# A DLRM tower on one core: the first twelve tables picked from for two pairs of sample tiles at once, with 512 columns

## The chip, the core and the metric

The kernel runs on one core of a Trainium2 chip. The metric is the time of one execution on the device in microseconds; of three runs the median was 380.68 us (379.69 to 380.78). The profile is of one execution of its own. A core has TensorE (PE, with its weight loads PEld), VectorE (DVE), ScalarE (ACT), GpSimd (POOL) and SyncE (SP), which run their own streams of instructions and wait for each other at semaphores.

## The reference

For 2048 samples, 26 embedding tables are looked up, one row of 128 floats from each. With the sample's dense vector that is 27 features. All dot products between two features (351) and the dense vector go through a perceptron of three layers.

```python
e = jnp.stack([tbl_0[ids[:, 0]], ..., tbl_25[ids[:, 25]]], axis=1)
combined = jnp.concatenate([dense[:, None, :], e], axis=1)
interactions = jnp.einsum('bfd,bgd->bfg', combined, combined)
z = interactions[:, iu, ju]                 # triu_indices(27, k=1)
h = jnp.concatenate([z, dense], axis=1)
h = jnp.maximum(h @ W_top1 + b_top1, 0.0)   # 479 -> 512
h = jnp.maximum(h @ W_top2 + b_top2, 0.0)   # 512 -> 256
y = h @ W_top3                              # 256 -> 1
```

All is float32. Most tables have 1,000 to 12,500 rows, one has 125,000.

## The kernel before, in words

The samples go in 16 tiles of 128, two tiles to a **pair** (`TPP = 2`), so there are eight pairs, 0 to 7, of 256 samples (`CW = 256`). For each pair the 27 features are brought into the tile `xt` (feature dimension on the partitions, two halves for two pairs in flight). They come in three ways:

- **dense**: ScalarE copies the dense columns.
- **turn**: GpSimd gathers 128 rows of a table by indirect DMA into the tile `x` (L375), three or four tables to a group, and TensorE turns a group by transposing matmuls (L414). ScalarE copies the result to `xt` (L541). `x` holds five groups (`XR = 5`): GpSimd may start group n once turn n − 5 is done (L372). Pairs 0 and 1 have eight groups each with 14 tables for a tile (sizes 4, 4, 3, 3), the others eight of four. Groups count on through the pairs: 0 to 7 are pair 0's, 8 to 15 pair 1's, 16 is the first of pair 2.
- **pick**: twelve tables of 1,000 rows (ten, `OH`, for every pair, and two more, `EXTRA`, for pairs 0 and 1) lie in SBUF whole, 125 partitions by 8 rows. VectorE compares the pair's ids, broadcast to all partitions, with the row's number: eight compares of 256 columns give eight pieces of a one-hot matrix (L628). TensorE multiplies each piece with the table's high and low part (L400, 16 matmuls into the PSUM tile `ps_t`), ScalarE copies the sum into every 27th word of `xt` (L530). There is one set of one-hot pieces: the first four may be overwritten when half of the matmuls of the pick before are done, the last four when all are.

A table is split once: SP loads it (L300), ScalarE rounds it to the high part (L514), VectorE subtracts to get the low part (L636). The two extra tables lie in the room of W1, so W1 is loaded behind their last pick.

For each pair **dots** follow in eight steps of 32 small matmuls (L439), each step copied out by ScalarE or VectorE in turn to `zs`; SP stores it to a scratch in DRAM and loads it back with pairs of features on the partitions; VectorE splits it (**split**), and **mlp1**, **mlp2**, **mlp3** follow on TensorE.

The order is written out by hand, as one list that each engine reads its own part of. `first_features` (L74) is pair 0's part: a pick, the table after next, a turn now and then. `phase(u)` (L90) picks and turns for pair u + 1 while the dots of pair u run, one step of dots and one turn behind most of its picks; from phase 1 on mlp1 and mlp2 of pair u − 1 stand behind picks 6 and 8. W1 is split (`w1`, L571, L657, L660) in phase 0 behind pick 8. TensorE takes its work in this order without overtaking.

The few lines on which the order of the start hangs:

```python
if n >= XR:
    pool.wait_ge(tp_ready, place[("turn",) + groups[n - XR]] + 1)      # GpSimd, L372
...
if k % H == 0:
    pe.wait_ge(tp_moved, last_of[u, k // H] + 1)                       # TensorE, dots
```

The first holds a gather behind the turn five groups before; the second holds a pair's dots until all its features of that tile have been moved to `xt`.

Of the kernel before, what the change touches and what calls it, by code (L numbers as in the profile page):

```python
# [12 lines left out]
P = 128  # L13
# [5 lines left out]
EXTRA_OF = [2, 2]  # L19
EARLY = len(EXTRA_OF)  # L20
# [28 lines left out]


def extras(v):

    return EXTRA_OF[v] if v < EARLY else 0


def picks_of(v):

    return list(range(OH, OH + extras(v))) + list(range(OH)) if v else list(range(OH + extras(v)))
# [14 lines left out]

def first_features():  # L74
# [3 lines left out]
    picks = picks_of(0)  # L78
    done = 0
    for k in picks:  # L80
        works.append(("pick", 0, k))
        if k + 2 < OH + EXTRA:
            works.append(("table", k + 2))
        n = max(0, (k - 1) * len(turns) // (len(picks) - 2))
        works += turns[done:n]
        done = max(done, n)
    return works + turns[done:]


def phase(u, pairs):  # L90
# [4 lines left out]
    picks = [("pick", v, k) for k in picks_of(v)]  # L95
    turns = [("turn", v, tl, j) for tl in range(TPP) for j in range(len(groups_of(v)))]
# [5 lines left out]
    if u:  # L102
        between[4].append(("split", u - 1))
        between[6].append(("mlp1", u - 1))
        if not last:
            between[8].append(("mlp2", u - 1))
# [5 lines left out]
    if not u:  # L112
        between[8].append(("w1",))
    works = [("dense", v)]
    while len(picks) > OH:
        works.append(picks.pop(0))
# [12 lines left out]
def dlrm_tower(nc, dense, dense_cols, ids, ids_rows, ids_rows_extra, gathered, picked, w1_pairs, w1_dense, b1, w2, b2, w3, z_dram,  # L129
# [17 lines left out]
    for u in range(NP - 1):  # L147
        program += phase(u, NP)
# [3 lines left out]
    inflow = [work for work in program if work[0] in ("pick", "turn")]  # L152
    place = {work: n for n, work in enumerate(inflow)}
    picks = [work for work in inflow if work[0] == "pick"]
    pick_place = {work: n for n, work in enumerate(picks)}
    last_of = {}
    for n, work in enumerate(inflow):
        for tl in range(TPP):
            if work[0] == "pick" or work[2] == tl:
                last_of[work[1], tl] = n  # L160
# [7 lines left out]
    with ExitStack() as ctx:  # L168
# [59 lines left out]
        ids_extra = [h12[:, EXTRA * v:EXTRA * (v + 1)].rearrange("p k n -> p (k n)").bitcast(I32) for v in range(EARLY)]  # L228
# [19 lines left out]
        ids_extra_loaded = sem("ids_extra_loaded")  # L248
# [48 lines left out]
        def _(sp):  # L297
# [33 lines left out]
            for k in range(OH + EXTRA):  # L331
                load_table(k)
# [53 lines left out]
        def _(pe):  # L386
            def pick(v, k):
# [3 lines left out]
                if n >= 2:  # L391
                    pe.wait_ge(tp_moved, n - 1)
# [379 lines left out]
```

## Time and profile before

| | |
|---|---|
| median of three runs | 380.68 us |
| profiled execution, whole time | 381.26 us |
| its span | 379.4 us |
| PE busy | 340.6 us (90%) |
| DVE busy | 259.0 us (68%) |
| POOL busy | 241.5 us (64%) |
| ACT busy | 145.1 us (38%) |
| all 640 + 32 compares on DVE (L628) | 198.7 + 10.2 us |
| 248 gathers on POOL (L375) | 239.5 us busy, 84.5 us idle just before them |

The span is what the trace covers; what lies around it, 1.8 us, is the same execution's start and end. A share of busy time over the whole span hides stages: the first 40th of the span has almost no TensorE work, and in the stage up to 53 us VectorE is never idle, while later it often is. GpSimd's 84.5 us of idle time just before gathers come almost all from 0.3 us between two of them, which count as time in which it waited for nothing that the profile shows; its time for a gather is thus 1.25 us rather than 0.97.

### The profile page before, as it was taken

What the parts mean: (1) busy time and instruction counts of PE and PEld (TensorE: products, weight loads), DVE (VectorE), ACT (ScalarE), POOL (GpSimd) and SP (SyncE); (2) the same over time, 40 slices, a digit from 0 to 9 for tenths busy, and PEclk for the clock granted to TensorE, in tenths of its full rate; (3) what the DMA queues carried; (4) which work ended last, traced back from release to release, by engine and by line L of the source; (5) the groups of instructions that cost most, each with busy time, mean ns of one, the idle gap of its engine ahead of it and who ended that gap; (6) DMA issues with size and microseconds to landing.
All of it is one profiled execution on the core that took longest, in us unless ns stands there. A gap on an engine that the chain in (4) does not pass through costs nothing.

```text
span 379.4 us, 13779 instructions
## 1 busy us (share of the span) xinstructions
PE 340.6 (90%) x5960; PEld 309.3 (82%) x5960; DVE 259.0 (68%) x767; ACT 145.1 (38%) x259; POOL 241.5 (64%) x258
## 2 busy tenths in 40 slices
PE   0657678998899999999999999999999999999996
PEld 0556567987798998898889998899889988898984
DVE  2799998787879367945878468945785577933320
ACT  2344534334433344423433344333433334324322
POOL 3777777777777777777677777776777777200010
DMA  8999734363626245532636254623544264303500
GB/s 225 292 265 265 186 120 109 102 163 87 156 78 161 74 137 112 139 77 70 166 80 155 76 147 97 160 70 107 134 103 125 69 172 91 70 2 61 88 27 0
DMA packets 67541, 45.71 MB, mean 120 GB/s; under 512 B 52031, under 2 KB 59215, under 8 KB 67482
## 3 DMA queue, kind: packets, MB, share of 16 engines
q1 hardware_dynamic: 54156, 16.05, 20.0%
q0 software_dynamic: 8016, 16.33, 16.7%
q10 hardware_dynamic: 5310, 12.45, 10.2%
q8 instruction: 47, 0.77, 0.8%
q14 instruction: 12, 0.10, 0.1%
HBM read 39.05 MB, written 5.76 MB: 118 GB/s over the span
## 4 chain that ended last, share of the span: by engine, by line
PE 78%; DVE 12%; issue 5%; ACT 2%; DMA 2%; ACTq 0%; DVEq 0%
PE ps_t L400 38%; PE ps_m L460 12%; PE ps_g L439 12%; DVE onehot L628 10%; PE ps_m L473 7%; PE ps_t L414 5%; DMA ids_b<-in_ids_rows 2%; PE ps_g L434 2%; PE ps_m L481 1%; ACT xt L530 1%; DVE table_lo L636 1%; ACT w_hi L571 0%; DVE zt_lo L684 0%; DVE zt_hi L679 0%; ACT table_hi L514 0%
## 5 line engine op out<-in xcount | busy, mean ns | idle before, releaser
L375 POOL DMA_INDIRECT x<-in_tbl,idx x248 | 239.5, 966 | 84.5 <-issue 70.4
L628 DVE TENSOR_SCALAR onehot<-ids_b,row_id 125x256 fp32r<-125x256 int32 x640 | 198.7, 381 | 87.5 <-PE ps_t L400 81.7
L400 PE MATMUL ps_t<-onehot,table_lo 125*128 125x256 f32 x640 | 165.4, 296 | 28.0 <-DVE onehot L628 13.9
L400 PE MATMUL ps_t<-onehot,table_hi 125*128 125x256 f32 x640 | 156.1, 282 | 0.6 <-issue 0.6
L400 PEld LDWEIGHTS ps_t<-onehot,table_lo 125*128 125x128 f32 x640 | 121.3, 190 | 39.7 <-issue 19.2
L400 PEld LDWEIGHTS ps_t<-onehot,table_hi 125*128 125x128 f32 x640 | 121.7, 190 | 0.1
L530 ACT COPY xt<-ps_t 128x256 f32<-128x256 f32 x84 | 57.1, 680 | 140.9 <-PE ps_t L400 138.6
L439 PE MATMUL ps_g<-xt 128*27 128x27 f32 x3584 | 52.6, 193 | 3.8 <-issue 1.5
L439 PEld LDWEIGHTS ps_g<-xt 128*27 128x27 f32 x3584 | 41.9, 104 | 16.6 <-issue 14.6
L541 ACT COPY xt<-ps_t 128x512 f32<-128x512 f32 (+1 forms) x64 | 46.7, 730 | 0.0
L414 PE MATMUL ps_t<-ident,x 128*128 128x128 f32 x248 | 37.6, 272 | 0.0
L473 PE MATMUL ps_m<-h,w_sb 128*128 128x256 f32 x128 | 29.2, 381 | 0.1
L414 PEld LDWEIGHTS ps_t<-ident,x 128*128 128x128 f32 x248 | 28.8, 140 | 0.0
L460 PE MATMUL ps_m<-zt_hi,w_lo 117*128 117x256 f32 x96 | 27.1, 282 | 0.0
L460 PE MATMUL ps_m<-zt_hi,w_hi 117*128 117x256 f32 x96 | 27.1, 282 | 0.0
L473 PEld LDWEIGHTS ps_m<-h,w_sb 128*128 128x128 f32 x128 | 23.7, 190 | 4.1 <-ACT h L579 1.1
L460 PE MATMUL ps_m<-zt_lo,w_hi 117*128 117x256 f32 x96 | 27.0, 281 | 0.0
L579 ACT ACTIVATE h<-ps_m,b_sb 128x256 f32<-128x256 f32 x32 | 15.2, 475 | 29.5 <-PE ps_m L460 29.5
L383 POOL DMA_DIRECT2D arrived<-z_scratch x2 | 1.2, 626 | 35.2 <-DMA z_scratch<-xt 35.2
L556 ACT COPY zs<-ps_g 128x216 f32<-128x216 f32 x28 | 9.5, 339 | 24.2 <-PE ps_g L439 22.4
L460 PEld LDWEIGHTS ps_m<-zt_lo,w_hi 117*128 117x128 f32 x96 | 18.2, 190 | 0.0
L460 PEld LDWEIGHTS ps_m<-zt_hi,w_lo 117*128 117x128 f32 x96 | 18.2, 189 | 0.0
(50 smaller groups left out, 213.4 us busy)
## 6 DMA issues: line engine op xcount, KB each, us to landing
ids_b<-in_ids_rows ACTq DMA_DIRECT2D x16, 640.0 KB
arrived<-in_tbl SPq DMA_DIRECT2D x12, 448.0 KB
z_scratch<-zs SPq DMA_DIRECT2D x56, 87.8 KB
x<-in_tbl,idx POOLq DMA_INDIRECT x248
arrived<-z_scratch SPq DMA_DIRECT2D x32, 58.5 KB
dn<-in_dense_cols ACTq DMA_DIRECT2D x8, 128.0 KB, 2.2
arrived<-z_scratch SPq DMA_DIRECT2D x15, 52.0 KB
arrived<-in_w_pairs SPq DMA_DIRECT2D x1, 702.0 KB
```

The lines of the kernel that those rows point to most:

```text
L375: pool.indirect_dma_start(x[:, n % XR, i, :], None, table, bass.IndirectOffsetOnAxis(ap=idx[:, v * TPP + tl, f:f + 1], axis=0))\
L400: mm = nc.tensor.matmul(ps_t[:, n % 2, 0:CW], tables[k][part][:, c * D:(c + 1) * D], onehot[0:VP, c, :], start=(c == 0 and part == 1), sto ...
L414: mm = nc.tensor.transpose(ps_t[:, n % 2, i * P:(i + 1) * P], x[:, g % XR, i, :], ident[:])
L434: mm = nc.tensor.matmul(ps_g[S // TWO * COLS * h:S // TWO * COLS * h + TWO * NF, k % DG, q * TWO * NF:(q + 1) * TWO * NF], two, two, start ...
L439: mm = nc.tensor.matmul(ps_g[COLS * s:COLS * s + NF, k % DG, q * NF:(q + 1) * NF], one, one, start=True, stop=True)
L460: mm = nc.tensor.matmul(bank_of_layer(u, "mlp1", m), w1_hl[w][0:rows, k, m * P:(m + 1) * P], cols, start=((k, w, z) == products[0]), stop= ...
L473: mm = nc.tensor.matmul(bank_of_layer(u, "mlp2", m), w2_sb[:, k, m * P:(m + 1) * P], h1[:, k, :], start=(k == 0), stop=(k == M1 - 1))
L530: nc.scalar.copy(xt[:, v % 2, :, feature], ps_t[:, n % 2, 0:CW]).then_inc(tp_moved, 1)
L541: nc.scalar.copy(xt[:, v % 2, tl * P:(tl + 1) * P, first:first + count], ps_t[:, n % 2, 0:count * P].rearrange("p (f b) -> p b f", f=count ...
L556: nc.scalar.copy(zs[:, t % 2, :, g * GQ:(g + 1) * GQ], ps_g[:, k % DG, 0:GQ * NF].rearrange("p (q g) -> p g q", q=GQ)).then_inc(dots_moved ...
L579: nc.scalar.activation(h1[:, m, :], bank_of_layer(u, "mlp1", m), ACT.Relu, bias=b1_sb[:, m:m + 1]).then_inc(mlp_moved, 1)
L628: last = nc.vector.tensor_scalar(onehot[0:VP, c, :], ids_k, row_id[0:VP, c:c + 1], None, ALU.is_equal)
```

## The change

Each of the twelve tables is picked from once for pairs 0 and 1 together: new work `both(k)` with 512 columns, pair 0's 256 and pair 1's 256. The one-hot pieces of 512 columns need twice the room, which is found in the tiles `zt_hi` and `zt_lo`, not yet in use; the result goes to the two banks of `ps_m` instead of `ps_t`, and one copy moves it to both halves of `xt`. The ids of both pairs are loaded in five parts of two or three tables into tiles not yet in use (`ids_b`, `zs`, `w2_sb`, `h12`), the last three behind picks 0, 1 and 2. Phase 0 falls away: behind the wide picks stand pair 0's eight steps of dots with pair 1's last turns, and phase 1 follows. `w1` moves from phase 0 to phase 1, behind its third pick. SP loads the first four tables at once, and every further one behind the wide pick of the fourth before it (`AHEAD = 4`); W2's load moves behind the last wide pick.

```diff
+EARLY = 2
+AHEAD = 4
 def first_features():
-    works = [("table", 0), ("table", 1), ("dense", 0)]
-    turns = [("turn", 0, tl, j) for tl in range(TPP) for j in range(len(groups_of(0)))]
...
+    turns = turns_of(0) + turns_of(1)
+    works = [("round", 0), ("table", 0), ("begin",), ("round", 1), ("table", 1), ("dense", 0), ("round", 2), ("dense", 1)]
+    for k in range(OH + EXTRA):
+        works.append(("both", k))
+        if k:
+            works.append(turns.pop(0))
+        if k + 3 < OH + EXTRA:
+            works.append(("round", k + 3))
+        if k + 2 < OH + EXTRA:
+            works.append(("table", k + 2))
+    for k in range(STEPS):
+        works.append(("dots", 0, k))
+        if k % 2 and turns:
+            works.append(turns.pop(0))
+    return works + turns + [("load_dense", 2)]
...
-    if not u:
-        between[8].append(("w1",))
+    if u == 1:
+        between[2].append(("w1",))
...
-    for u in range(NP - 1):
+    for u in range(1, NP - 1):
         program += phase(u, NP)
...
             for k in range(OH + EXTRA):
+                if k >= AHEAD:
+                    sp.wait_ge(tp_ready, place["both", k - AHEAD] + 1)
                 load_table(k)
-            sp.dma_start(w2_sb[:], w2.rearrange("(k p) n -> p k n", p=P)).then_inc(weights_loaded, 16)
...
+            sp.dma_start(w2_sb[:], w2.rearrange("(k p) n -> p k n", p=P)).then_inc(weights_loaded, 16)
...
+            def both(k):
+                pe.wait_ge(low_ready, k + 1)
+                products(("both", k), k, ps_m[:, bank["both", k], :], wide)
...
+            def move_both(k):
+                n = place["both", k]
+                act.wait_ge(tp_ready, n + 1)
+                feature = NX + k if k < OH else NX - 1 - (k - OH)
+                nc.scalar.copy(xt[:].rearrange("p i b f -> p (i b) f")[:, :, feature], ps_m[:, bank["both", k], :]).then_inc(tp_moved, 1)
+                if k + 2 < len(EARLY_IDS):
+                    load_early_ids(k + 2)
...
-                    last = nc.vector.tensor_scalar(onehot[0:VP, c, :], ids_k,
-                                                   row_id[0:VP, c:c + 1], None, ALU.is_equal)
+                    last = nc.vector.tensor_scalar(hots[c], ids_k, row_id[0:VP, c:c + 1], None, ALU.is_equal)
```

On VectorE, the start of the program before, from its second instruction on (`onehot` are the compares, `table_lo` the subtractions):

```order
L704 MEMSET ps_g 128x2048
L628 TENSOR_SCALAR onehot<-ids_b,row_id 125x256 x8
L636 TENSOR_TENSOR table_lo<-arrived,table_hi 125x1024 x2
L628 TENSOR_SCALAR onehot<-ids_b,row_id 125x256 x8
L636 TENSOR_TENSOR table_lo<-arrived,table_hi 125x1024
```

The same place in the changed kernel; `zt_hi` and `zt_lo` hold the last four pieces of the wide one-hot matrix:

```order
L755 MEMSET ps_g 128x2048
L677 TENSOR_TENSOR table_lo<-arrived,table_hi 125x1024
L670 TENSOR_SCALAR onehot<-ids_b,row_id 125x512 x4
L670 TENSOR_SCALAR zt_hi<-ids_b,row_id 125x512 x2
L670 TENSOR_SCALAR zt_lo<-ids_b,row_id 125x512 x2
L677 TENSOR_TENSOR table_lo<-arrived,table_hi 125x1024
```

The first subtraction now stands ahead of the first compares, and eight compares of a table have 512 columns instead of 256; from there on compares and subtractions alternate in both.

On TensorE, in phase 0 before, between two picks for pair 1:

```order
L400 MATMUL ps_t<-onehot,table_lo 128x256
L400 MATMUL ps_t<-onehot,table_hi 128x256
L414 MATMUL ps_t<-ident,x 128x128 x4
L439 MATMUL ps_g<-xt 27x27 x32
L400 MATMUL ps_t<-onehot,table_lo 128x256
L400 MATMUL ps_t<-onehot,table_hi 128x256
```

On TensorE after, from the last matmuls of the last wide pick to the first of pick (2, 0):

```order
L418 MATMUL ps_m<-zt_lo,w_lo 128x512
L418 MATMUL ps_m<-zt_lo,w_hi 128x512
L439 MATMUL ps_t<-ident,x 128x128 x3
L464 MATMUL ps_g<-xt 27x27 x64
L439 MATMUL ps_t<-ident,x 128x128 x3
L464 MATMUL ps_g<-xt 27x27 x64
L439 MATMUL ps_t<-ident,x 128x128 x4
L464 MATMUL ps_g<-xt 27x27 x64
L439 MATMUL ps_t<-ident,x 128x128 x4
L464 MATMUL ps_g<-xt 27x27 x64
L439 MATMUL ps_t<-ident,x 128x128 x6
L418 MATMUL ps_t<-onehot,table_lo 128x256
```

Pair 0's dots (27x27) stood one step at a time between picks of 16 matmuls; now all eight steps stand together, with pair 1's last turns between them. The turn of three ahead of them is turn 10, directly behind the last wide pick; the six at the end are turns 14 and 15.

## Rows read from the trace of the kernel before

**Rows 1.** busy time by stretch: us, then each engine's busy us, granted clock, DMA

```profile
19.23:52.83 33.60, 23.56 (x167) 20.34 (x168) 33.60 (x82) 16.62 (x24) 25.44 (x27) 1.00 0.87 227
97.53:118.04 20.51, 19.81 (x437) 17.78 (x437) 16.83 (x54) 6.99 (x13) 15.63 (x17) 1.00 0.50 121
```

**Rows 2.** VectorE in order of time: start, us, operation [idle before]

```profile
8.72 2.62 DVE L628 TENSOR_SCALAR onehot<-ids_b,row_id 125x256 fp32r<-125x256 int32 x8 [5.71 <-DMA ids_b<-in_ids_rows]
22.86 2.63 DVE L628 TENSOR_SCALAR onehot<-ids_b,row_id 125x256 fp32r<-125x256 int32 x8
25.41 1.27 DVE L636 TENSOR_TENSOR table_lo<-arrived,table_hi 125x1024 fp32r<-125x1024 f32 x1
26.61 2.63 DVE L628 TENSOR_SCALAR onehot<-ids_b,row_id 125x256 fp32r<-125x256 int32 x8
...
128.28 2.53 DVE L628 TENSOR_SCALAR onehot<-ids_b,row_id 125x256 fp32r<-125x256 int32 x8 [5.00 <-PE ps_t L400]
```

**Rows 3.** GpSimd's gathers in order of time

```profile
18.59 1.53 POOL L375 DMA_INDIRECT x<-in_tbl,idx  x1 [0.30 <-issue]
74.49 0.94 POOL L375 DMA_INDIRECT x<-in_tbl,idx  x1 [0.30 <-issue]
76.98 0.94 POOL L375 DMA_INDIRECT x<-in_tbl,idx  x1 [0.30 <-issue]
108.10 0.94 POOL L375 DMA_INDIRECT x<-in_tbl,idx  x1 [0.30 <-issue]
123.47 0.94 POOL L375 DMA_INDIRECT x<-in_tbl,idx  x1 [0.30 <-issue]
231.95 0.95 POOL L375 DMA_INDIRECT x<-in_tbl,idx  x1 [0.30 <-issue]
```

**Rows 4.** GpSimd's waits, 0 to 150 us: us in total, times, longest

```profile
POOL x L375 <- PE ps_t L414: 1.5, 5, 0.3
```

**Rows 5.** TensorE in order of time: a pick's first matmul, two turns

```profile
97.53 0.36 PE L400 MATMUL ps_t<-onehot,table_lo 125*128 125x256 f32 x1 [1.65 <-DVE onehot L628]
118.04 0.60 PE L414 MATMUL ps_t<-ident,x 128*128 128x128 f32 x4
242.61 0.60 PE L414 MATMUL ps_t<-ident,x 128*128 128x128 f32 x4
```

**Rows 6.** VectorE by shape, 0 to 150 us: busy us, mean ns

```profile
L657 DVE TENSOR_TENSOR w_lo<-arrived,w_hi 117x1536 fp32r<-117x1536 f32 x1 | 1.8, 1758 | 0.3 <-ACT w_hi L571 0.3
L660 DVE TENSOR_TENSOR w_lo<-arrived,w_hi 128x512 fp32r<-128x512 f32 x1 | 0.7, 686 | 0.0
L679 DVE CAST zt_hi<-arrived 117x768 fp32r<-117x768 f32 x1 | 0.5, 547 | 0.0
L671 DVE CAST zt_hi<-dn 128x256 fp32r<-128x256 f32 x1 | 0.3, 274 | 0.0
```

**Rows 7.** VectorE in order of time, inside one pick's compares

```profile
24.43 0.34 DVE L628 TENSOR_SCALAR onehot<-ids_b,row_id 125x256 fp32r<-125x256 int32 x1
24.69 0.54 DVE L628 TENSOR_SCALAR onehot<-ids_b,row_id 125x256 fp32r<-125x256 int32 x1
```

**Rows 8.** the chain that ended last: start, us, what

```profile
12.73 3.75 PE ps_t L400 x16
73.01 2.07 PE ps_t L400 x16
75.41 0.84 PE ps_g L439 x53
```

**Rows 9.** ScalarE by shape, 0 to 100 us

```profile
L530 ACT COPY xt<-ps_t 128x256 f32<-128x256 f32 x25 | 16.9, 677 | 48.4 <-PE ps_t L400 48.4
```

**Rows 10.** DMA issues by line: count, KB each, median us to landing

```profile
idx<-in_ids ACTq DMA_DIRECT2D x1, 208.0 KB, 5.3
arrived<-z_scratch POOLq DMA_DIRECT2D x1, 52.0 KB, 2.2
```

More of the change, by code:

```diff
@@ L94, in phase @@
     last = v == pairs - 1
-    picks = [("pick", v, k) for k in picks_of(v)]
-    turns = [("turn", v, tl, j) for tl in range(TPP) for j in range(len(groups_of(v)))]
+    picks = [("pick", v, k) for k in range(OH)]
+    turns = turns_of(v)
     between = [[] for _ in range(OH)]
@@ L101, in phase @@
         between[SOON_DOTS[k] if last else SLOTS[k]].append(("dots", u, k))
[L102 to L106, printed above, removed]
+    between[4].append(("split", u - 1))
+    between[6].append(("mlp1", u - 1))
+    if not last:
+        between[8].append(("mlp2", u - 1))
+    if u == 1:
+        between[2].append(("w1",))
     if u >= 2:
@@ L146, in dlrm_tower @@
     program = first_features()
-    for u in range(NP - 1):
+    for u in range(1, NP - 1):
         program += phase(u, NP)
     program += last_dots_and_perceptrons(NP)
-    inflow = [work for work in program if work[0] in ("pick", "turn")]
+    inflow = [work for work in program if work[0] in ("both", "pick", "turn")]
     place = {work: n for n, work in enumerate(inflow)}
-    picks = [work for work in inflow if work[0] == "pick"]
+    bank, room_after, used_by = {}, {}, {}
+    for n, work in enumerate(inflow):
+        of_both = work[0] == "both"
+        bank[work] = sum((w[0] == "both") == of_both for w in inflow[:n]) % 2
+        room_after[work] = used_by.get((of_both, bank[work]), -1) + 1
+        used_by[of_both, bank[work]] = n
+    picks = [work for work in inflow if work[0] != "turn"]
     pick_place = {work: n for n, work in enumerate(picks)}
@@ L157, in dlrm_tower @@
     for n, work in enumerate(inflow):
-        for tl in range(TPP):
-            if work[0] == "pick" or work[2] == tl:
-                last_of[work[1], tl] = n
+        for v in range(EARLY) if work[0] == "both" else work[1:2]:
+            for tl in range(TPP):
+                if work[0] != "turn" or work[2] == tl:
+                    last_of[v, tl] = n
     groups = [(v, tl, j) for v in range(NP) for tl in range(TPP) for j in range(len(groups_of(v)))]
@@ L399, in pick @@
                     for part in (1, 0):
[L400 removed]
+                        mm = nc.tensor.matmul(out, tables[k][part][:, c * D:(c + 1) * D], hots[c],
                                               start=(c == 0 and part == 1), stop=(c == VC - 1 and part == 0))
@@ L485, in _ @@
             pe.wait_ge(ones_ready, 1)
-            serve = {"pick": pick, "turn": turn, "dots": dots, "mlp1": mlp1, "mlp2": mlp2, "mlp3": mlp3}
+            serve = {"both": both, "pick": pick, "turn": turn, "dots": dots, "mlp1": mlp1, "mlp2": mlp2, "mlp3": mlp3}
             for work in program:
@@ L595, in _ @@
                           ids.bitcast(U32).rearrange("(p t) f -> p (t f)", p=P)).then_inc(idx_loaded, 16)
-            load_ids_b(0, 0)
+            load_early_ids(0)
             load_dense(0)
-            load_ids_b(0, 1)
-            for v in range(EARLY):
-                load_ids_extra(v)
+            load_early_ids(1)
             load_dense(1)
-            serve = {"table": round_table, "dense": move_dense, "pick": move_pick, "turn": move_turn, "dots": move_dots,
+            serve = {"round": round_table, "dense": move_dense, "both": move_both, "pick": move_pick, "turn": move_turn, "dots": move_dots,
                      "load_dense": load_dense, "w1": move_w1, "mlp1": move_mlp1, "mlp2": move_mlp2, "mlp3": move_mlp3}
```

111 lines of the change are left out of this document (60 added, 51 removed).

## The prediction

> **What bounds the kernel now.** I read the busy times by stretch first. In the table stage, from 19.2 to 52.8 us, VectorE is busy for the whole 33.60 us and TensorE for 23.56; in the phases later TensorE is (19.81 of 20.51 us from 97.5 to 118.0) [rows 1]. So one engine sets the pace early and another later. Then VectorE in order of time: for a table it makes eight compares of 256 columns (22.86 to 25.41, 2.55 us) and one subtraction (25.41 to 26.61, 1.20 us), together 3.75 us, with no wait between [rows 2]. That stage serves pair 0 alone; pair 1 has the same twelve tables compared once more behind it, beside pair 0's dots.
>
> The third view decides more than these: GpSimd. It issues a gather every 1.25 us (74.49, and two gathers later 76.98), and in the first 150 us it waited for a turn five times, 0.3 us at most, which is its usual distance between gathers [rows 3, 4]. Once it has begun it runs without a pause, and nothing that the other engines do early makes it faster. What counts is its lead: the sixth group of pair 2 has its last gather issued at 108.10 + 0.94 = 109.04 us, and TensorE turns it at 118.04 [rows 3, 5]. That is 9.0 us, less the time to land. This lead is all by which the rest of the kernel can be pulled forward.
>
> **The table stage, part by part.** Removed are pair 1's twelve picks (16 matmuls of 256 columns and eight compares each); pair 0's picks become twice as wide. VectorE's cost for a table is bounded from both sides: if a compare costs the same at any width, eight stay at 2.55 us; if it doubles, 5.10. Between lie two column rates of this engine: its casts go from 274 ns for 256 columns to 547 for 768, 0.53 ns a column; its subtractions of two tensors from 686 ns for 512 to 1758 for 1536, 1.05 ns a column [rows 6]. Two compares of one pick start 24.69 − 24.43 = 0.26 us apart [rows 7], while 256 columns at 1.05 ns are 0.27 us before any fixed cost. The compare is under that, so I take the casts' rate: 256 more columns are 0.137 us, eight times that 1.09, so 3.64 us, and with the subtraction P = 4.84 us a table. The ends are P = 3.75 and 6.30.
>
> TensorE makes a pick of 256 columns in 2.07 us [rows 8]; with 512 it is at most 4.14 (the granted clock reads 1.00, the 2.4 GHz level, from 19 us on [rows 1]), and with a turn of four, up to 0.6 [rows 5], 4.7. That is just under P, so VectorE paces. The first pick of the program took 3.75 us [rows 8], so its wide form up to 7.5 if it stays slow. ScalarE's copy of a pick into every 27th word is 677 ns for 256 [rows 9]; for 512 I take the double, 1.4 us.
>
> Sum: the first compare starts at 8.72, where a DMA of ids ended its wait [rows 2]; another broadcast of ids is awaited there now, in smaller pieces. The compares of table 0 last to 12.4, the subtraction to 13.6. TensorE starts behind the first four compares, at 10.7, takes 3.75 for its first half (slow), and so lets table 1's compares begin at 14.5 and their second half at 16.6; they end at 18.4, table 2's begin at 19.6. From there P by P: the twelfth table's begin at 19.6 + 9 × 4.84 = 63.2 and end at 66.8, and 0.14 + 2.07 later, at 69.0, the last pick is done. Then its copy, 1.4 (all of pair 0 must have been moved before its first dots); eight steps of dots at 0.84 [rows 8], 6.7; four turns, 2.4 at most: 79.5. The sixteenth and last group of the two pairs has its last gather issued at 76.98 + 0.94 and lands some 2.2 us later [rows 3, 10], 80.1; its turn ends the stage at about 80.6. Pick (2, 0) began at 97.53 before [rows 5].
>
> So TensorE comes 17 us earlier, but its data doesn't. Pair 2's groups come at GpSimd's pace, 5.0 us for four gathers, while a pick, its turn and its dots take about 3.5. TensorE will wait at each of the first six turns, and take the sixth when it has landed: 109.04 + 2.2 = 111.2 instead of 118.04. The gain is 6.8 us. It does not need the sum above to be exact: the sixth turn stood 20.5 us behind the phase's start, and W1's split, which moves into this phase, kept TensorE waiting for 1.65 [rows 5], so any start before 111.2 − 20.5 − 1.7 = 89 us gives the same.
>
> **What stays of it.** Later waits of GpSimd for a turn only shrink when turns come earlier. The tightest group later on is turned at 242.61, its last gather out at 231.95 + 0.95 [rows 3, 5]: 9.7 − 6.8 leaves 2.9 us, more than 2.2 for landing. So the 6.8 us reach the end.
>
> **Edits that I cost at nothing.** SP's new waits: behind a waiting table stand only later tables and the small weights. A table is issued when the pick four ahead is done and cast one pick and one copy later, P + 1.4 = 6.2 us, against a landing of 2.2 to 5.3 by the nearest rows [rows 10]; if it takes longer, ScalarE stands at the cast, and VectorE's order still leaves it most of another P. W1 and W2 are loaded behind the last pick, at 69, and used from phase 1's third pick on. The stores of pair 0's z now come in one go; their product is due behind the sixth turn, at 111, some 30 us after the last of these dots. The ids of tables 5 to 11 are loaded behind picks 0 to 2, two picks or more ahead of their use.
>
> The profiled execution took 381.26 us (span 379.4), 0.6 above the median of the three runs, 380.68. 381.26 − 6.8 = 374.5; on the median's scale **373.9 us**.
>
> Own range: a landing of 5.3 us instead of 2.2 takes 3.1 off the gain; an early slow gather (18.59, 1.53 us [rows 3]) may lose its 0.6 with fewer table loads beside it, and a landing shorter than 2.2 could give another 1. So 372.3 to 377.0.
>
> **Rivals.**
> 1. *The compare goes at the subtraction's column rate.* 2.55 + 8 × 0.268 = 4.69, P = 5.89. Then the ring of five gather buffers decides: group 15 may be gathered only behind turn 10, which stands behind the last wide pick. In the forecast that is 69.0 + 0.6 = 69.6, 4.9 us before GpSimd comes to it (74.49). With P = 5.89 it is ten times 1.05 later, 80.1; all gathers from there on are 5.6 us late and 1.2 us of gain are left: 379.5. Against it: the 0.26 us.
> 2. *Slower: the compare doubles with its columns.* P = 6.30, turn 10 is done at 84.2, GpSimd stands for 9.7 us at group 15 and the sixth turn of pair 2 comes 2.9 us later than before: 383.6. It decides from P = 6.0 on, where the wait at the ring (6.8 us) has eaten the lead. For it: VectorE is full, so the whole stage hangs on P. Against it: a compare would have to have no fixed cost at all.
> 3. *The wider compares hold up the gathers.* Here it would work so: a gather that comes while a compare runs waits for its end, and that is 0.137 us longer now. With a wait at each of some 48 gathers from 8.7 to 69 us, 6.6 us are lost and 0.2 is left: 380.5. Against it: a gather takes 0.94 us with 0.30 before it at 74.49 as well as at 123.47, in a stretch of 5 us where VectorE is idle [rows 2, 3]. The Trainium skill speaks for it ("SBUF — State Buffer", Who interferes with whom): a VectorE operation in a mode that uses two ports and a GpSimd operation exclude each other for a whole instruction, and it is the writing of GpSimd's DMA descriptors that starves. By that rule wider compares mean longer locks; those two rows show no loss on GpSimd's side.
> 4. *No gain for another reason*: the first ids land many us late, or TensorE falls to its 1.2 GHz level within the stage. There are 8 us to spare before either counts; about 380.7.
>
> **How the numbers follow.** Forecast 0.72; rival 1, 0.08; rival 2, 0.06; rival 3, 0.08; rival 4, 0.06. A measurement of this kernel tells 0.3%, 1.1 us, from no change: under 379.5 is faster, over 381.8 slower. The forecast, the better half of rival 1 and a rest of the others are faster (0.79); the other half of rival 1, rival 3 and half of 4 are the same (0.12); rival 2 and a rest are slower (0.09). The range goes from 372.3 to 379.5, which takes in rival 1's value and leaves out somewhat under 0.2.
>
> **What would show it.** In the changed profile: compares of 512 columns some 0.40 us apart and a table every 4.8 to 5.0 us on VectorE; the last wide pick done near 69; GpSimd's gathers at their old times until pair 2, with no wait over 0.3 us; TensorE waiting for the landing of x at up to six turns from about 85 to 111; from then on the old order, 7 us earlier. It is wrong if a table takes 6 us, if gathers come more than 1.25 us apart during the wide picks, or if pair 2's sixth turn comes later than 114.

## The result, and the profile after

The changed kernel takes 397.19 us (median of four runs, 395.38 to 397.46), the kernel before beside it 380.44 us: a ratio of 1.0433, interval 1.0398 to 1.0468. The forecast was 373.9 us: the change costs 16.8 us where a gain of 6.8 was expected.

The page of the profiled execution (span, busy times, GpSimd's gathers as a group):

```profile
span 395.1 us, 13265 instructions
PE 342.3 (87%) x5768; PEld 304.2 (77%) x5768; DVE 237.9 (60%) x671; ACT 146.0 (37%) x247; POOL 260.8 (66%) x258
L397 POOL DMA_INDIRECT x<-in_tbl,idx x248 | 258.7, 1043 | 81.0 <-issue 71.3
```

VectorE got rid of 21 us of work, as it should (259.0 to 237.9 us busy). GpSimd, which does exactly the gathers that it did, is busy for 19.2 us more with them (239.5 to 258.7). Where these lie is read from its busy time from 5 us to the last gather of pair 1: us, then busy us and count. Before:

```profile
5.00:78.20 73.20, 54.86 (x56) 1.00 0.72 193
```

After:

```profile
5.00:97.80 92.80, 74.76 (x56) 0.92 0.62 171
```

The same 56 gathers take 19.9 us longer, and the pauses between them, 55 of about 0.3 us, are what they were: GpSimd waited for nobody. The gathers themselves got longer. In order of time (start, us, operation, idle before in brackets), where [rows 3] had 0.94:

```profile
27.02 2.08 POOL L397 DMA_INDIRECT x<-in_tbl,idx  x1 [0.30 <-issue]
29.41 4.00 POOL L397 DMA_INDIRECT x<-in_tbl,idx  x1 [0.31 <-issue]
33.71 2.41 POOL L397 DMA_INDIRECT x<-in_tbl,idx  x1 [0.30 <-issue]
36.43 1.28 POOL L397 DMA_INDIRECT x<-in_tbl,idx  x1 [0.30 <-issue]
38.01 4.00 POOL L397 DMA_INDIRECT x<-in_tbl,idx  x1 [0.30 <-issue]
42.31 1.53 POOL L397 DMA_INDIRECT x<-in_tbl,idx  x1 [0.31 <-issue]
44.15 0.94 POOL L397 DMA_INDIRECT x<-in_tbl,idx  x1 [0.30 <-issue]
```

VectorE in the same stretch (x4 and x2 are wide compares back to back):

```profile
28.90 1.21 DVE L677 TENSOR_TENSOR table_lo<-arrived,table_hi 125x1024 fp32r<-125x1024 f32 x1
30.04 1.66 DVE L670 TENSOR_SCALAR onehot<-ids_b,row_id 125x512 fp32r<-125x512 int32 x4
31.62 0.87 DVE L670 TENSOR_SCALAR zt_hi<-ids_b,row_id 125x512 fp32r<-125x512 int32 x2
32.42 0.87 DVE L670 TENSOR_SCALAR zt_lo<-ids_b,row_id 125x512 fp32r<-125x512 int32 x2
33.21 1.21 DVE L677 TENSOR_TENSOR table_lo<-arrived,table_hi 125x1024 fp32r<-125x1024 f32 x1
...
41.81 1.21 DVE L677 TENSOR_TENSOR table_lo<-arrived,table_hi 125x1024 fp32r<-125x1024 f32 x1
52.36 0.88 DVE L670 TENSOR_SCALAR onehot<-zs,row_id 125x512 fp32r<-125x512 int32 x2 [9.34 <-PE ps_m L418]
```

The gather begun at 29.41 ends at 33.41, 0.20 us after a subtraction began at 33.21. The one begun at 38.01 ends at 42.01, again 0.20 after the subtraction of 41.81; the one of 27.02 ends 0.20 after that of 28.90. Two of these three stood still through a whole row of eight wide compares and got on when the subtraction behind it started. Then VectorE has nothing to do for 9.34 us, and at once a gather takes 0.94.

That idle time has its cause in the gathers: TensorE waits for the rows, and VectorE for TensorE. TensorE's waits from 0 to 132 us (us in total, times, longest; the 12.0 us of the second line are the program's start):

```profile
PE ps_t L439 <- DMA x<-in_tbl,idx: 26.3, 9, 7.7
PE ps_m L418 <- DVE onehot L670: 12.2, 2, 12.0
```

So the first gather of pair 2 starts at 97.94 instead of 78.22, and the sixth turn of pair 2, which [rows 5] had at 118.04, comes here:

```profile
131.88 1.09 PE L439 MATMUL ps_t<-ident,x 128*128 128x128 f32 x4 [3.16 <-DMA x<-in_tbl,idx]
```

That is 13.8 us later: the last gather of its group was issued at 128.21, and the rows came 3.67 us behind it. From there the order is the old one, with one more loss: the next turn is 16.1 us later than before (145.10 against 128.96). TensorE's granted clock was at the 1.2 GHz level from 45 to 52, 83 to 90 and 96 to 103 us, beside waits for rows; GpSimd, on which this turn hangs, did not wait through any of them. It fell once more at this turn, behind its wait of 3.16 us:

```profile
132.00:146.00 14.00, 14.00 (x194) 13.43 (x195) 4.30 (x15) 3.96 (x8) 10.39 (x11) 0.81 0.22 60
```

The columns are those of [rows 1]; TensorE is busy for all of the 14.00 us, and 0.81 is the granted clock: part of the stretch (131 to 137 us) lies at the 1.2 GHz level, where the kernel before had 1.00 in every stretch. Of the end, 15.8 us later (last turn at 360.04 against 344.22), 13.8 are thus the gathers and their landing, and some 2 the clock by this row; no run changed the clock alone.

### The profile page after: what moved, and what is told of

It reads as the page before. It is cut to its first block, busy times and chain, and to the rows that moved or that the text cites. A ratio compares the mean times of both kernels' runs of the same rounds, so it can differ in the third digit from the quotient of the medians.

```text
span 395.1 us, 13265 instructions
## 1 busy us (share of the span) xinstructions
PE 342.3 (87%) x5768; PEld 304.2 (77%) x5768; DVE 237.9 (60%) x671; ACT 146.0 (37%) x247; POOL 260.8 (66%) x258
## 4 chain that ended last, share of the span: by engine, by line
PE 64%; POOL 20%; issue 7%; DMA 5%; DVE 3%; ACT 1%; DVEq 0%
PE ps_t L418 28%; POOL x L397 20%; PE ps_m L485 12%; PE ps_g L464 10%; PE ps_m L498 7%; PE ps_t L439 5%; DMA x<-in_tbl,idx 4%; DVE onehot L670 2%; PE ps_g L459 2%; DMA idx<-in_ids 1%; PE ps_m L506 1%; ACT xt L571 1%; DVE zt_lo L725 0%; ACT xt L582 0%; DVE zt_hi L720 0%
## 5 line engine op out<-in xcount | busy, mean ns | idle before, releaser
L397 POOL DMA_INDIRECT x<-in_tbl,idx x248 | 258.7, 1043 | 81.0 <-issue 71.3
L670 DVE TENSOR_SCALAR onehot<-ids_b,row_id 125x256 fp32r<-125x256 int32 (+1 forms) x500 | 157.5, 384 | 86.5 <-PE ps_t L418 77.9
L418 PE MATMUL ps_t<-onehot,table_lo 125*128 125x256 f32 x480 | 124.7, 297 | 2.9 <-DVE onehot L670 2.0
L418 PE MATMUL ps_t<-onehot,table_hi 125*128 125x256 f32 x480 | 118.2, 284 | 0.1
L418 PEld LDWEIGHTS ps_t<-onehot,table_lo 125*128 125x128 f32 x480 | 92.3, 192 | 8.2 <-ACT xt L582 3.6
L418 PEld LDWEIGHTS ps_t<-onehot,table_hi 125*128 125x128 f32 x480 | 92.7, 193 | 0.1
L571 ACT COPY xt<-ps_t 128x256 f32<-128x256 f32 x60 | 40.8, 680 | 94.0 <-PE ps_t L418 93.0
L418 PE MATMUL ps_m<-onehot,table_lo 125*128 125x512 f32 x40 | 18.5, 462 | 12.4 <-DVE onehot L670 12.2
L692 DVE COPY zs<-ps_g 128x216 f32<-128x216 f32 x28 | 10.5, 374 | 23.3 <-PE ps_g L464 23.1
L559 ACT COPY xt<-ps_m 128x512 f32<-128x512 f32 x12 | 14.5, 1211 | 22.9 <-PE ps_m L418 22.9
```

Source lines behind the costliest of these rows:

```text
L397: pool.indirect_dma_start(x[:, n % XR, i, :], None, table, bass.IndirectOffsetOnAxis(ap=idx[:, v * TPP + tl, f:f + 1], axis=0))\
L418: mm = nc.tensor.matmul(out, tables[k][part][:, c * D:(c + 1) * D], hots[c], start=(c == 0 and part == 1), stop=(c == VC - 1 and part == 0))
L559: nc.scalar.copy(xt[:].rearrange("p i b f -> p (i b) f")[:, :, feature], ps_m[:, bank["both", k], :]).then_inc(tp_moved, 1)
L571: nc.scalar.copy(xt[:, v % 2, :, NX + k], ps_t[:, bank["pick", v, k], 0:CW]).then_inc(tp_moved, 1)
L670: last = nc.vector.tensor_scalar(hots[c], ids_k, row_id[0:VP, c:c + 1], None, ALU.is_equal)
L692: nc.vector.tensor_copy(zs[:, t % 2, :, g * GQ:(g + 1) * GQ], ps_g[:, k % DG, 0:GQ * NF].rearrange("p (q g) -> p g q", q=GQ))\
```

## The experiments

Theory A: a row of wide compares on VectorE holds up the gathers. Theory B: the gathers are late on the DMA side, by the paced table loads or the ids in small pieces. Theory C: a VectorE that is always busy starves GpSimd, whatever it does. The runs in one table; "table" is the distance of two wide picks, "in 40 us" the gathers begun or running from 20 to 60 us, "issued" the end of the last gather of pair 2's sixth group, "turn" its turn. The kernel before took 379.7 to 380.8 us beside them.

| kernel | table | in 40 us | issued | turn | time |
|---|---|---|---|---|---|
| before | 3.75 | 33 | 109.0 | 118.0 | 380.4 |
| changed | 4.30 | 21 | 128.2 | 131.9 | 397.2 |
| e1 narrow compares | 6.1 | 30 | 120.5 | 126.7 | 389.5 |
| e2 all tables loaded at once | 4.3 | 22 | 127.1 | 131.3 | 395.1 |
| e3 compares of two tensors | 6.1 | 30 | 121.3 | 127.2 | 390.9 |
| e4 subtraction in 4 pieces | 4.7 | 26 | 118.5 | 121.9 | 386.0 |
| e5 3 short pieces, 1 long | 4.8 | 26 | 118.4 | 122.8 | 386.4 |
| e6 ids side by side | 4.3 | 22 | 125.1 | 129.8 | 392.2 |
| e7 subtraction in 8 pieces | 5.0 | 32 | 110.6 | 115.1 | 378.1 |
| e8 every second compare of two tensors | 5.1 | 21 | 131.6 | 134.9 | 399.5 |
| e9 more work between pieces | 5.3 | 31 | 114.2 | 119.9 | 382.5 |
| e10 pieces closer | 5.2 | 32 | 111.4 | 115.9 | 378.6 |
| e13 short compares of two tensors | 5.2 | 24 | 121.2 | 125.0 | 387.8 |
| e11 = e7, W1 split early | 5.0 | 32 | 109.5 | 114.7 | 378.2 |
| e12 = e11, ids later | 5.0 | 32 | 111.0 | 112.7 | 375.8 |

The fences below with one line show, for GpSimd's gathers alone, the stretch, its us, their busy us and count, the granted clock and the DMA engines. The changed kernel's:

```profile
20.00:60.00 40.00, 33.91 (x21) 0.91 0.74 205
```

**e1, narrow compares.**

```diff
-                    last = nc.vector.tensor_scalar(hots[c], ids_k, row_id[0:VP, c:c + 1], None, ALU.is_equal)
+                        nc.vector.tensor_scalar(hots[c][:, 0], ids_k[:, 0], row_id[0:VP, c:c + 1], None, ALU.is_equal)
+                        last = nc.vector.tensor_scalar(hots[c][:, 1], ids_k[:, 1], row_id[0:VP, c:c + 1], None, ALU.is_equal)
```

> Edit: every wide compare is made as two compares of 256 columns, the rest as in the changed kernel. Theory A (a row of 512-column compares keeps GpSimd's gathers waiting on VectorE's side, narrow ones let them in): gathers 1.25 us apart again from 20 to 70 us; VectorE pays for it with the holds of the kernel before (eight narrow compares 2.55 us), so a table takes 2 x 2.55 + 1.2 = 6.3 us, the ring of five x buffers holds group 15 as in rival 2, and the time is about 383 us (381 to 386). Theory B (the gathers are late for a reason on the DMA side, the paced table loads or the ids in small pieces): gathers as slow as in the changed kernel, up to 4 us each, on a longer stage: 397 us or more. Theory C (any VectorE without idle time starves GpSimd, whatever its instructions): also 397 us or more.

389.5 us, ratio 1.0261 (1.0234 to 1.0287). The gathers are back:

```profile
20.00:60.00 40.00, 28.59 (x30) 1.00 0.74 218
```

They are 0.95 us each; what keeps their number under 33 is the ring of five buffers. GpSimd's waits from 0 to 100 us:

```profile
POOL x L397 <- PE ps_t L439: 9.6, 7, 2.4
```

This is rival 2's mechanism; that 9.7 us were forecast (at one group) and 9.6 measured (over seven waits) is chance. B and C fall: VectorE has no idle time at all from 20 to 60 us here (40.00 us busy), and the loads are issued by the same rule. The time is 6 us above what A expected. TensorE was late as well, which A had left out: pick (2, 0) began at 102.5, past the 89 us from which the prediction said that it counts.

**e2, no pacing of the table loads.**

```diff
-AHEAD = 4
+AHEAD = 12
```

> Edit: SP loads all twelve tables at once, no table waits for a pick. Theory A: no change, 396 to 398 us, gathers of up to 4 us that end with VectorE's subtractions. Theory B: gathers 0.94 to 1.0 us each, 1.25 apart, pair 2's sixth turn near 111 us and the time 374 to 381 us. Theory C: as A.

395.1 us, ratio 1.0379 (1.0331 to 1.0427), 1 us under A's range; the interval overlaps that of the changed kernel. The gathers stay slow:

```profile
20.00:60.00 40.00, 33.60 (x22) 0.96 0.70 199
```

B falls for the loads; its other part, the ids in small pieces, falls with e1 above and e7 below, which load them as the changed kernel does. **e6** takes another rival, that a compare which reads its ids in two runs far apart keeps the gathers out; here each table's ids of both pairs stand side by side:

```diff
-        early_ids = [room[:, 0:EARLY * (end - first) * CW].rearrange("p (v k n) -> p v k n", v=EARLY, n=CW)
+        early_ids = [room[:, 0:EARLY * (end - first) * CW].rearrange("p (k v n) -> p v k n", v=EARLY, n=CW)
...
-                    ids_k = early_ids[i][0:VP, :, at, :]
-                    hots = [hot.rearrange("p (v n) -> p v n", v=EARLY) for hot in wide]
+                    ids_k = early_ids[i][0:VP, :, at, :].rearrange("p v n -> p (v n)")
+                    hots = wide
```

> Edit: the ids of the two pairs stand side by side for each table, so that a wide compare reads 512 words in one run instead of two runs of 256 far apart; all else as in the changed kernel. Theory A (the wide compares themselves): no change, 395 to 399 us. Rival (the input in two runs makes the compare hold the gathers off): gathers 1.25 us apart as with narrow compares, 374 to 380 us.

A single run, 392.2 us, under the range that A gave, but with the same slow gathers, 33.53 us for 22:

```profile
20.00:60.00 40.00, 33.53 (x22) 1.00 0.80 217
```

**e3, compares of two tensors.** The same 512 columns, another kind of operation:

```diff
-                    last = nc.vector.tensor_scalar(hots[c], ids_k, row_id[0:VP, c:c + 1], None, ALU.is_equal)
+                        last = nc.vector.tensor_tensor(out=hots[c], in0=ids_k, in1=row_id[0:VP, c:c + 1].unsqueeze(2).to_broadcast([VP, EARLY, CW]), op=ALU.is_equal)
```

> Edit: the wide compare has the same 512 columns but is an operation of two tensors (the row number spread along the columns as the second input), the kind that the subtraction is, behind which the gathers end in the changed kernel. By the subtraction of 512 columns (0.69 us) eight take 5.5 us and a table 6.7. Theory A (what keeps the gathers out is the kind of the compare, tensor with a scalar): gathers 1.25 us apart up to group 15, then a wait at the ring: turn 10 at 69.6 + 10 x 1.86 = 88 us instead of 74.5, less the 6.8 us of lead: about 387 us (383 to 392). Theory A' (what keeps them out is the length of the instructions, whatever their kind): gathers at least as late as in the changed kernel, on a longer stage: over 400 us. Theory B: gathers as slow as in the changed kernel, over 397 us.

390.9 us, ratio 1.0303 (1.0284 to 1.0321), and 30 gathers in 40 us although these compares are longer (0.60 us apart against 0.395):

```profile
20.00:60.00 40.00, 30.35 (x30) 1.00 0.73 217
```

Length alone (A') is therefore not the cause; a row of compares of another kind, though longer, lets the gathers in. But some gathers take 1.43 us here, and that pattern recurs below.

**e4, e5, e7: openings in the row.** The subtraction of a table is cut into pieces that stand between the wide compares (e4: 256 columns behind every second; e5: 32, 928, 32, 32; e7: 128 behind each):

```diff
+PIECES = [128] * 8
...
+                    if work[0] == "both":
+                        t = k if c < HALF else k + 1
+                        if 2 <= t < OH + EXTRA:
+                            split_piece(t, (c + HALF) % VC)
```

> Edit: from the third table on the subtraction is cut into four pieces of 256 columns, and one stands behind every second wide compare instead of all four behind the eighth. Theory A: a gather gets in at each piece, so it waits 0.8 us at most instead of 3.2; gathers 1.25 to 1.5 us apart, a table every 4.6 us, pair 2's sixth turn at 111 to 117 us and the time 374 to 381 us. Theory B: as the changed kernel, 396 to 398 us. Theory C: VectorE is as full as before, 396 us or more.

386.0 us, ratio 1.0156 (1.0129 to 1.0183): about two thirds of the loss are gone, more than B or C allow, less than A hoped.

```profile
20.00:60.00 40.00, 32.35 (x26) 1.00 0.76 220
```

> Edit: as the run with four pieces, but three of them are of 32 columns and the fourth of 928 (behind the eighth compare). It tells whether GpSimd needs only an instruction of two tensors in VectorE's row, however short, or time in it. If the kind is enough: gathers about 1.25 us on average from 20 to 60 us and 384 to 388 us, as with four equal pieces. If it needs time: gathers of 2 us and more in that stretch, as in the changed kernel, and 394 to 399 us.

A single run, 386.4 us: the first of the two outcomes. A piece of 32 columns does as well as one of 256.

```profile
20.00:60.00 40.00, 32.38 (x26) 1.00 0.80 224
```

> Edit: the subtraction is cut into eight pieces of 128 columns, one behind every wide compare. By the run with four pieces (256 columns 0.33 us apart, 1024 whole 1.13) a piece of 128 takes 0.19 us, so a table 3.16 + 8 x 0.19 = 4.7 us. Theory A: a gather never waits for more than one compare, 0.4 us; gathers 1.25 to 1.4 us apart, pair 2's sixth turn at 112 to 118 us, 375 to 382 us. If a piece must be long enough for GpSimd to get in: gathers as with four pieces or worse, 386 us or more.

378.1 us, ratio 0.9936 (0.9901 to 0.9970): faster than the changed kernel and, by 0.6%, than the one before, with more instructions on VectorE and a longer table (5.0 against 4.3 us).

```profile
20.00:60.00 40.00, 30.36 (x32) 1.00 0.81 227
```

This shows the cause: the picks are as wide, only the compares no longer stand in a row, and the gathers are 0.96 us each. In order of time GpSimd and VectorE have locked into one beat of 1.26 us, two compares and two pieces:

```profile
31.12 0.96 POOL L398 DMA_INDIRECT x<-in_tbl,idx  x1 [0.30 <-issue]
32.38 0.96 POOL L398 DMA_INDIRECT x<-in_tbl,idx  x1 [0.30 <-issue]
```

```profile
31.18 0.47 DVE L680 TENSOR_SCALAR onehot<-ids_b,row_id 125x512 fp32r<-125x512 int32 x1
31.58 0.28 DVE L656 TENSOR_TENSOR table_lo<-arrived,table_hi 125x128 fp32r<-125x128 f32 x1
31.78 0.55 DVE L680 TENSOR_SCALAR onehot<-ids_b,row_id 125x512 fp32r<-125x512 int32 x1
32.25 0.27 DVE L656 TENSOR_TENSOR table_lo<-arrived,table_hi 125x128 fp32r<-125x128 f32 x1
32.44 0.48 DVE L680 TENSOR_SCALAR zt_hi<-ids_b,row_id 125x512 fp32r<-125x512 int32 x1
```

Every second compare is 0.55 us long instead of 0.47: here VectorE gives way by 0.08, where in the changed kernel 94 of 96 wide compares took 0.47 to 0.49.

**e8, every second compare of two tensors.** The edit of e3 for odd c only.

> Edit: every second wide compare is made as an operation of two tensors (0.60 us apart in the run that made all so), the others stay; the subtraction is whole again. A table takes 4 x 0.395 + 4 x 0.60 + 1.14 = 5.1 us, under the 6.0 from which the ring of x buffers decides. Theory A: gathers 1.25 to 1.4 us apart, pair 2's sixth turn at 111 to 117 us, 374 to 381 us. If rows of tensor-with-scalar compares are not what keeps the gathers out: gathers of 2 us and more, over 390 us.

399.5 us, ratio 1.0503 (1.0423 to 1.0583), the slowest of all. A miss for A as put so far: an operation of two tensors stands behind every wide compare of the old kind, and yet 21 gathers in 40 us. The gathers repeat with the table's 5.1 us:

```profile
30.06 2.83 POOL L397 DMA_INDIRECT x<-in_tbl,idx  x1 [0.31 <-issue]
33.20 1.69 POOL L397 DMA_INDIRECT x<-in_tbl,idx  x1 [0.30 <-issue]
```

```profile
29.86 0.48 DVE L673 TENSOR_SCALAR zt_lo<-ids_b,row_id 125x512 fp32r<-125x512 int32 x1
30.25 0.68 DVE L671 TENSOR_TENSOR zt_lo<-ids_b,row_id 125x512 fp32r<-125x512 int32 x1
30.85 1.22 DVE L680 TENSOR_TENSOR table_lo<-arrived,table_hi 125x1024 fp32r<-125x1024 f32 x1
...
32.99 0.48 DVE L673 TENSOR_SCALAR onehot<-ids_b,row_id 125x512 fp32r<-125x512 int32 x1
33.38 0.68 DVE L671 TENSOR_TENSOR onehot<-ids_b,row_id 125x512 fp32r<-125x512 int32 x1
```

The gather of 30.06 ends at 32.89, 0.82 after the subtraction's end (32.07); that of 33.20 ends at 34.88, 0.82 after the end of the two-tensor compare (34.06). To these two gathers an operation of two tensors was not open while it ran.

**e9 and e10: is it the beat?** Theory D said that gathers are fast where a whole number of openings is just over their own 1.25 us. e9 gives VectorE more to do between two openings (pieces of 2 x 128 columns behind every second compare, which is cut into 480 and 32), e10 puts the openings closer (seven pieces of 64 columns, one of 576).

> Edit: as the run with four pieces, but VectorE gets more to do between two openings: each opening is two subtractions of 128 columns behind every second compare, and every second compare is cut into 480 and 32 columns. By the rows so far an opening comes every 1.29 us (1.12 to 1.28 with four pieces) and a table takes 5.2 us. Theory D (a gather gets in only where a subtraction begins, so its turn comes in whole steps of the distance of two openings, and it is fast where a whole number of steps is just over its own 1.25 us): gathers about 1.0 us each and 1.3 us apart from 20 to 60 us, and the whole 376 to 381 us although VectorE does more. Theory A alone (the wait is what VectorE does between two openings): gathers as with four pieces or longer, 1.55 us apart or more, and 386 us or more.

> Edit: as the run with eight pieces, but seven of 64 columns and one of 576: an opening every 0.52 us, and once a table 1.05. Theory D: two steps (1.05 us) are under a gather's own 1.25, three are 1.57, so gathers some 1.5 to 1.6 us apart from 20 to 60 us and 384 us or more, although VectorE is open more often. Theory A alone: a gather waits less than with eight equal pieces, 1.25 us apart, 376 to 379 us.

e9: 382.5 us (a single run), 31 gathers in 40 us and 1.33 us apart, as D said and A did not, though 1.5 us slower than D's range. e10: 378.6 us (a single run), 32 gathers, as A said and D did not.

```profile
20.00:60.00 40.00, 30.55 (x32) 1.00 0.79 230
```

So D is no general rule. e9 against e4 has more work on VectorE and faster gathers, but it also has twice as many pieces and cut compares: that the beat did it is not shown.

**e13, short compares of two tensors.** The subtraction whole again, every wide compare cut into 480 columns and 32 of two tensors.

```diff
-                    last = nc.vector.tensor_scalar(hots[c], ids_k, row_id[0:VP, c:c + 1], None, ALU.is_equal)
+                        nc.vector.tensor_scalar(hots[c][:, :, 0:240], ids_k[:, :, 0:240], row_id[0:VP, c:c + 1], None, ALU.is_equal)
+                        last = nc.vector.tensor_tensor(out=hots[c][:, :, 240:CW], in0=ids_k[:, :, 240:CW], in1=row_id[0:VP, c:c + 1].unsqueeze(2).to_broadcast([VP, EARLY, CW - 240]), op=ALU.is_equal)
```

> Edit to the changed kernel: the subtraction is whole; every wide compare is cut into 480 columns as before and 32 columns as an operation of two tensors (the row number spread along the columns), so that such an operation begins about every 0.5 us. If any operation of two tensors lets a gather in where it begins (and the run with every second compare so made was slow because its openings lay 1.0 us apart): gathers 0.95 to 1.1 us each from 20 to 60 us, as with seven pieces of 64 columns, and 378 to 384 us. If that compare is no opening, unlike the subtraction: gathers of 2 us and more, 392 us or more.

387.8 us (a single run), between the two: in each table two gathers take 0.94 and 1.04 us and one 2.27, the one that begins just ahead of the whole subtraction (30.69, subtraction 30.77 to 31.98).

**What the gathers' rows say together.** Two moments of a gather are held up, each by something else:

| kernel | gather begins | VectorE is then in | which ends | gather ends | after it |
|---|---|---|---|---|---|
| before | 18.59 | subtraction from 18.08 | 19.31 | 20.13 | 0.82 |
| before | 94.81 | W1's subtraction from 93.91 | 95.67 | 96.49 | 0.82 |
| changed | 42.31 | subtraction from 41.81 | 43.02 | 43.84 | 0.82 |
| e3 | 28.36 | subtraction from 27.76 | 28.97 | 29.79 | 0.82 |
| e7 | 104.32 | W1's subtraction from 104.23 | 105.99 | 106.81 | 0.82 |

The e7 case has no wide compare near it:

```profile
104.32 2.49 POOL L398 DMA_INDIRECT x<-in_tbl,idx  x1 [0.30 <-issue]
```

```profile
104.23 1.76 DVE L715 TENSOR_TENSOR w_lo<-arrived,w_hi 117x1536 fp32r<-117x1536 f32 x1 [3.33 <-ACT w_hi L613]
```

In these five rows a gather that begins inside an operation of two tensors waits for its end and then takes 0.82 us more. Later in its course it can be held a second time, by a row of wide compares, and then ends some 0.20 us after the next operation of two tensors begins (among others the three above, e4's of 27.64 at a piece of 29.09, e5's of 24.80 at a piece of 32 columns of 26.50, e13's of 30.69 at 32.76). Not all rows follow: in the changed kernel the gathers of 24.30 and 33.71 ended inside a row of compares, and e8's first let two boundaries pass. That there are two moments is worked out from these ends, not seen; what decides at a boundary stays open.

What separates the fast gathers from the slow ones in a full row is when they begin. In the kernel before, all 28 gathers begun from 20.4 to 54.2 us begin 0.01 to 0.07 us after the start of an instruction of VectorE and take 0.94 or 0.95 us, as this one behind the subtraction of 25.41 [rows 2]:

```profile
25.43 0.94 POOL L375 DMA_INDIRECT x<-in_tbl,idx  x1 [0.30 <-issue]
```

VectorE gives way each time, and an instruction of it begins again just where the next gather does. With 512 columns that is lost: the ten gathers of the changed kernel begun from 19 to 43 us begin 0.10 to 0.80 us into an instruction and take 1.18 to 4.00. In e1, of 42 gathers begun from 19 to 80 us, 33 begin in step and take 0.94 or 0.95; the other nine take 0.96 to 4.49. The slowest came out of step by a wait at the ring, began 0.17 us into a compare of 256 columns, and ended 0.82 after the end of the subtraction behind the row (64.91):

```profile
61.24 4.49 POOL L397 DMA_INDIRECT x<-in_tbl,idx  x1 [2.18 <-PE ps_t L439]
```

```profile
63.70 1.21 DVE L681 TENSOR_TENSOR table_lo<-arrived,table_hi 125x1024 fp32r<-125x1024 f32 x1
```

So a row of narrow compares can hold a gather too. That the moment of beginning decides is read from these rows; no run moved that moment alone.

The Trainium skill ("SBUF — State Buffer", Who interferes with whom) has a rule of this shape: an operation in a two-port mode and GpSimd exclude each other for the whole instruction, one with two SBUF inputs keeps off only GpSimd's reads, not its writes, and who issues first goes first. The trace agrees with the last where a subtraction was well under way first (the five rows above); begun 0.01 us after a subtraction's start (32.92 in the kernel before), a gather takes 0.94 and the subtraction 1.27 instead of 1.21. On the second, no row tells a gather's reads from its writes. For the first, no row shows whether the compares run in such a mode, and the measured wait is not one instruction's length: not one compare of 0.395 us is waited for but the row, up to 4.00 - 0.94 = 3.06 us, while rows of 256-column compares (e1) cost a gather nothing in most cases and up to 3.55 in one.

**e11 and e12: what was left.** In e7 the gathers of the sixth group were issued at 110.6, nearly the forecast's 109.0, but TensorE took them at 115.05. It had waited 3.9 us for compares behind W1's split, which itself came late (VectorE idle for 3.33 us ahead of it, row above). e11 moves the split into pair 0's dots (the first two places of the diff, and W2's load behind two stores of z); e12 has the last line as well, which delays a load of ids:

```diff
-    if u == 1:
-        between[2].append(("w1",))
+        if k == STEPS - 2:
+            works.append(("w1",))
...
-                    if k == end - 1 and v + 1 < NP:
+                    if k == (end - 1 if h else end + 1) and v + 1 < NP:
```

> Edit: as the run with eight equal pieces, with W1's split moved from phase 1 to pair 0's dots (behind its seventh step, where VectorE is mostly idle), and W2's load behind the first two stores of z. In the run with eight pieces TensorE waited 3.9 us for the compares behind W1's split and GpSimd had a gather of 2.49 us beside it. If these two are what kept pair 2's sixth turn at 115.0 us where the last gather of its group could have been landed at 109.0 + 1.7 = 110.7: it comes at 110.5 to 112 us, the time is 374 to 376 us. If the stall in the dots (3.3 us, with no wait of the program) or the start of phase 1 at 89.6 us is what counts: no change, 377 to 379 us.

378.2 us, ratio 0.9951 (0.9923 to 0.9979): not faster than e7. The wait for VectorE is gone, and another stands in its place, for rows whose gather was out at 109.51:

```profile
114.65 0.63 PE L441 MATMUL ps_t<-ident,x 128*128 128x128 f32 x4 [3.98 <-DMA x<-in_tbl,idx]
```

e11's DMA issues from 104 to 116 us (KB each):

```profile
ids_b<-in_ids_rows ACTq DMA_DIRECT2D x1, 640.0 KB
z_scratch<-zs SPq DMA_DIRECT2D x4, 87.8 KB
```

> Edit: as the run with W1's split early, with the first half of the next pair's ids loaded two picks later in every phase (behind the seventh pick instead of the fifth). In the run before it the last gather of pair 2's sixth group was issued at 109.5 us and TensorE got the rows at 114.65, beside a load of ids of 640 KB and four stores of z in packets under 512 bytes. If the ids' load delays the rows: landing some 2 us behind the issue, sixth turn at 111.5 to 112.5 us, 374 to 377 us. If the stores of z do: no change at 114 to 115 us, 377 to 379 us.

375.8 us, ratio 0.9883 (0.9847 to 0.9919), the fastest version: the ids' load was it. The gathers were out at 111.03, and the turn follows 1.7 us behind, with no wait for rows:

```profile
112.74 0.63 PE L441 MATMUL ps_t<-ident,x 128*128 128x128 f32 x4
```

The last turn is at 338.40 instead of 344.22.

## Why the prediction was wrong

- **The step that failed: gathers at 1.25 us whatever VectorE does.** The prediction said that GpSimd runs "without a pause" and that "nothing that the other engines do early makes it faster"; it took for granted that nothing makes it slower either, so that only its lead counts. The gathers took 19.9 us more over 56, during the wide compares and subtractions. The sixth turn came at 131.9 instead of 111.2: 19.2 us for the issue, 1.5 for the landing. With the 2 us put down to the clock that is the miss of 23.3 us (397.2 against 373.9), all but 0.6.
- **Rival 3 had the mechanism and mis-sized it.** It priced a gather's wait at the part by which a compare got longer, 0.137 us, for 48 gathers 6.6 us, and gave it 0.08. Measured, a gather waits up to 3.06 us, as it often doesn't get in between two wide compares. The two rows against the rival were read wrongly: 0.94 us at 74.49 as at 123.47 [rows 3] did not show that VectorE is harmless, only that at 74.49 it was VectorE that gave way (its compare of 75.05 took 0.50 us instead of 0.34). In the table stage the two were in step: a table took 3.75 us, just three gathers of 1.25, and VectorE gave way by 0.21 us in one compare for two of the three and by 0.06 in the subtraction for the third. The compare of 24.69 is 0.54 us long and the one ahead of it 0.34 [rows 7]. Likewise the slow gather of 18.59 [rows 3] was put down to the table loads beside it; it began inside a subtraction (table above).
- **VectorE's cost of a table** was forecast as 4.84 us and is 4.30 where it runs undisturbed (30.04 to 34.34). The column rate was right: compares 0.395 us apart, forecast 0.26 + 0.137. The mistake is in the sum: the 2.55 us of eight narrow compares [rows 2] held two of those 0.21-us holds; 8 x 0.395 is 3.16, not 3.64. It is the same cause from the other side.
- **TensorE's wide pick** (at most 4.14) and ScalarE's copy (1.4) held: sixteen matmuls 0.23 us apart, 3.7 us, and 1.21.
- **The last wide pick at 69 us**: 78.2. TensorE's turns waited for rows, and VectorE for TensorE (9.34 us at once).
- **SP's pacing costs nothing**: right as far as e2 tells (395.1 against 397.2, intervals that overlap).
- **W1's split in phase 1, 1.7 us**: 3.9 in e7, where nothing hid it; and the subtraction held a gather for 1.5 us more. **Landing of 2.2 us**: 3.67 in the changed kernel and 5.1 in e11 (109.51 to 114.65), beside 640 KB of ids; at most 1.7 without (e12). The range's other end, 5.3, covered it.
- **The gain at the sixth turn reaches the end**: shown in e12, where the gathers keep their pace. The sixth turn is 5.3 us earlier than before, the last 5.8, the time 4.2 less (375.8 against 379.9); 1.9 are left to the forecast of 373.9.
- **The clock** was a part of rival 4 only; some 2 us of the miss lie in a stretch in which TensorE ran at its lower level after it had waited.

## What to carry to other kernels

An engine with a steady pace beside a full neighbour is not proof that they don't disturb each other: look which of the two gives way, at which moment of the neighbour's row its instructions begin, and for the single slow instance and what ran when it began. Before making VectorE's instructions longer beside GpSimd's gathers, ask where in the row a gather can get in; cutting another operation into pieces and putting one behind each long compare cost 0.7 us a table and brought the gathers of pair 2 forward by 17.6 us (128.2 to 110.6). And when one engine is pulled forward, list what is issued beside the transfer that now has no lead: here a load two picks later brought a turn 1.9 us forward.

## What the runs showed of the hardware

- A row of 512-column compares held a gather for up to 3.06 us, a row of 256-column ones a gather begun out of step for 3.55 (e1); a piece of a subtraction of only 32 columns lets it on (e5).
- More work on VectorE can make GpSimd faster: e9's table is 0.6 us longer than e4's and its gathers 1.02 us instead of 1.25.
- TensorE stood in the middle of a step of dots, with no wait of the program, at the same matmul in e1, e3, e5, e7 and e9 to e13, for 2.9 to 5.1 us, behind the issue of W1's load. In e12:

```profile
80.40 0.36 PE L466 MATMUL ps_g<-xt 128*27 128x27 f32 x23 [2.85 <-issue]
```

Moving W2's load away (e11) did not remove it; the cause was not tested.
